# A fused attention and expert block: the lead into attention reordered, row maxima copied straight into the stack, maxima 44 blocks ahead instead of 48

## What was changed

The six copies of heads 2 and 3 of the first stack are issued by ScalarE's queue instead of SyncE's, and so are those of heads 0 and 1 of the second stack. The ones rows of the third stack are set later, after the weights of group 2 are split. The four projections of group 1 are given to TensorE in halves of four and three matmuls behind items 3 to 10 of the lead, instead of whole behind items 2, 5, 8 and 11. The rows of maxima no longer go through a scratch tensor in HBM (two stores, a wait, four loads) but in eight copies from the split tiles into the stack, with a semaphore for each pair of heads. `AHEAD` is 44 instead of 48.

```diff
--- before.py
+++ after.py
@@ -473,15 +473,15 @@
         pool.tensor_tensor(self.parts[:, (self.Q_LO, self.K_LO)[a], half], self.proj_f[:, u % 2],
                            f32(self.parts[:, (self.Q_HI, self.K_HI)[a], half]), ALU.subtract).then_inc(self.parts_ok, 1)
 
-    def load_stack(self, sp, g):
-        sp.wait_ge(self.parts_ok, self.parts_count(g, 3))
-        sp.wait_ge(self.ones_ok, 2 * min(g + 1, self.STACKS))
+    def load_stack(self, eng, g, some=range(GH)):
+        eng.wait_ge(self.parts_ok, self.parts_count(g, 3))
+        eng.wait_ge(self.ones_ok, 2 * min(g + 1, self.STACKS))
         kinds = (slice(self.Q_HI, self.K_HI + 1), slice(self.Q_HI, self.K_LO + 1, 2), slice(self.Q_LO, self.K_HI + 1, 2))
-        for h in range(GH):
+        for h in some:
             for q, kind in enumerate(kinds):
                 row = (h % 2) * self.BLOCK + q * HD
-                sp.dma_start(f32(self.stacks[g % self.STACKS][row:row + HD, h // 2]).rearrange("p a b n -> p a (b n)"),
-                             f32(self.parts[h * HP:h * HP + HD, kind]).rearrange("p a b n -> p a (b n)"))\
+                eng.dma_start(f32(self.stacks[g % self.STACKS][row:row + HD, h // 2]).rearrange("p a b n -> p a (b n)"),
+                              f32(self.parts[h * HP:h * HP + HD, kind]).rearrange("p a b n -> p a (b n)"))\
                   .then_inc(self.stack_ld[h], 16)
 
 
@@ -575,7 +575,7 @@
                           .then_inc(bias_ld, 16)
             sp.wait_ge(w_split, 4)
             load_group_weights(sp, w_qkv, wqk_raw, w_ld, 1)
-            heads.load_stack(sp, 0)
+            heads.load_stack(sp, 0, (0, 1))
 
         @block.gpsimd
         def _(pool):
@@ -654,6 +654,7 @@
                     heads.whole(act, 0, u, mod_ps[u % 2])
 
             rounds((5, high_part), (3, remainder), (0, normalise), extra=first_group)
+            heads.load_stack(act, 0, (2, 3))
 
         @block.vector
         def _(dve):
@@ -807,7 +808,7 @@
 BLOCKS = 2 * GH * QT
 PAIR_BLOCKS = 2
 S_BANKS = 3
-AHEAD = 48
+AHEAD = 44
 RATE = 4
 PROJ_AT = (1, 4, 7, 10)
 UNITS = len(PROJ_AT)
@@ -884,7 +885,6 @@
         o_sb = sb(ctx, "o_sb", [P, 2, HALF])
         rsum = sb(ctx, "rsum", [P, 2, QT * GH])
         o_norm = sb(ctx, "o_norm", [P, 2, QT * GH, HD])
-        rows_dram = nc.dram_tensor("rows_scratch", (GG, 2, 2, 2, PAIRS * QT, P), F32, kind="Internal").ap()
         late.tail_buffers(sb, ctx)
 
         s_ps = [pb(ctx, f"s_ps{i}", [P, HALF]) for i in range(S_BANKS)]
@@ -896,8 +896,7 @@
         max_free = sem(ctx, "max_free")
         rowmax_ok = sem(ctx, "rowmax_ok")
         rows_step = sem(ctx, "rows_step")
-        rows_ld = [sem(ctx, f"rows_ld{i}") for i in range(2)]
-        rows_st = [sem(ctx, f"rows_st{i}") for i in range(2)]
+        rows_ld = [[sem(ctx, f"rows_ld{i}_{j}") for j in range(PAIRS)] for i in range(2)]
         slot_mm = sem(ctx, "slot_mm")
         slot_free = sem(ctx, "slot_free")
         pv_free = sem(ctx, "pv_free")
@@ -928,16 +927,15 @@
             def load_rows_of_max(g, half):
 
                 sp.wait_ge(max_free, 2 + plan.rows_at[2 * g + half] + 1)
-                for part, rows in enumerate((rows_hi, rows_lo)):
-                    sp.dma_start(rows_dram[g, half, part].rearrange("a b n -> (a b) n"), f32(rows[:, half]))\
-                      .then_inc(rows_st[half], 16)
-                sp.wait_ge(rows_st[half], 32 * (g + 1))
-                for part in range(2):
-                    for hh in range(2):
-                        row = hh * heads.BLOCK + heads.MAX_ROW + part
-                        sp.dma_start(f32(stack[g % heads.STACKS][row:row + 1, :, 0, half]),
-                                     rows_dram[g, half, part, hh].rearrange("(a j t) n -> a j (t n)", a=1, j=PAIRS))\
-                          .then_inc(rows_ld[half], 16)
+                for j in range(PAIRS):
+                    for part, rows in enumerate((rows_hi, rows_lo)):
+                        for hh in range(2):
+                            row = hh * heads.BLOCK + heads.MAX_ROW + part
+                            r = slice((hh * PAIRS + j) * QT, (hh * PAIRS + j + 1) * QT)
+                            sp.dma_start(f32(stack[g % heads.STACKS][row:row + 1, j, 0, half])
+                                         .rearrange("a (t n) -> a t n", t=QT),
+                                         f32(rows[r, half]))\
+                              .then_inc(rows_ld[half][j], 16)
 
             def store(g, half):
                 sp.wait_ge(max_free, 2 + plan.out_at[2 * g + half] + 1)
@@ -947,7 +945,7 @@
 
             load_w(2)
             load_rows_of_max(0, 0)
-            load_stack(1)
+            heads.load_stack(sp, 1, (2, 3))
             for g in range(GG):
                 load_w(g + 3)
                 if g >= 1:
@@ -1007,13 +1005,14 @@
                 nc.gpsimd.tensor_tensor(heads.parts[:, lo, half], heads.proj_f[:, u % 2],
                                         f32(heads.parts[:, hi, half]), ALU.subtract).then_inc(parts_ok, 1)
 
-            heads.ones_rows(pool, 2)
             split_w(1)
             late.clear_bias_rows(nc.gpsimd)
             for g in range(1, GG):
                 for u in range(UNITS):
                     parts(g, u)
                 split_w(g + 1)
+                if g == 1:
+                    heads.ones_rows(pool, 2)
                 if g - 2 == 1:
                     late.split_expert_biases(nc.gpsimd)
                 if 1 <= g - 2 < 1 + H // C:
@@ -1051,6 +1050,7 @@
 
             for u in range(UNITS):
                 project(1, u)
+            heads.load_stack(act, 1, (0, 1))
             for g in range(GG):
                 for st in range(STEPS):
                     for h in range(GH):
@@ -1084,7 +1084,8 @@
                 bank = max_bank(n)
                 dve.wait_ge(max_mm, n + 1)
                 if g >= 1:
-                    dve.wait_ge(rows_ld[half], 64 * g)
+                    for j in range(PAIRS):
+                        dve.wait_ge(rows_ld[half][j], 64 * g)
                 nc.vector.tensor_copy(rows_hi[:, half], bank[0:GH * QT, 0:P]).then_inc(rows_step, 1)
                 dve.wait_ge(rows_step, turn + 1)
                 nc.vector.tensor_tensor(rows_lo[:, half], bank[0:GH * QT, 0:P], f32(rows_hi[:, half]),
@@ -1167,7 +1168,7 @@
             def scores(g, st, j):
                 half, kt, s = st // KT, st % KT, g % heads.STACKS
                 if kt == 0:
-                    pe.wait_ge(rows_ld[half], 64 * (g + 1))
+                    pe.wait_ge(rows_ld[half][j], 64 * (g + 1))
                 for hh in range(2):
                     k = score_item(g, st, 2 * j + hh)
                     pe.wait_ge(slot_free, k + 1)
@@ -1192,8 +1193,9 @@
 
             for i, it in enumerate(plan.lead):
                 item(*it)
-                if i in (2, 5, 8, 11):
-                    project(1, i // 3, slice(0, len(PRODUCTS)))
+                if 3 <= i < 3 + 2 * UNITS:
+                    unit, second = divmod(i - 3, 2)
+                    project(1, unit, slice(4, len(PRODUCTS)) if second else slice(0, 4))
             for g in range(GG):
                 for st in range(STEPS):
                     items = plan.steps[STEPS * g + st]
```

## The computation

```python
def _L0_cond_ref(x, c, ...):          # x (2, 1024, 288), c (2, 288), 16 heads of 18
    mod = jax.nn.silu(c) @ w_adaln + b_adaln
    sh_msa, sc_msa, g_msa, sh_mlp, sc_mlp, g_mlp = jnp.split(mod, 6, axis=-1)
    h = _modulate(_ln(x), sh_msa, sc_msa)
    qkv = (h @ w_qkv + b_qkv).reshape(B, N, 3, nh, hd).transpose(2, 0, 3, 1, 4)
    q, k, v = (qkv[0], qkv[1], qkv[2])
    attn = jax.nn.softmax(jnp.einsum('bhqd,bhkd->bhqk', q, k) * hd ** (-0.5), axis=-1)
    o = jnp.einsum('bhqk,bhkd->bhqd', attn, v).transpose(0, 2, 1, 3).reshape(B, N, C)
    o = o @ w_proj + b_proj
    x = x + g_msa[:, None, :] * o
    xf = _modulate(_ln(x), sh_mlp, sc_mlp).reshape(-1, C)
    topk_logits, topk_idx = jax.lax.top_k(xf @ w_gate, 2)      # of 4 experts
    gates = jax.nn.softmax(topk_logits, axis=-1)
    cw = jnp.sum(jax.nn.one_hot(topk_idx, 4) * gates[..., None], axis=1)
    hmid = jax.nn.gelu(jnp.einsum('tc,ech->eth', xf, w1) + b1[:, None, :], approximate=True)
    eo = jnp.einsum('eth,ehc->etc', hmid, w2) + b2[:, None, :]
    moe = jnp.einsum('te,etc->tc', cw, eo).reshape(B, N, C)
    return x + g_mlp[:, None, :] * moe
```

## The kernel as it stood

| what | value |
|---|---|
| time, median of 3 runs | 940.77 us (940.33 to 941.25) |
| the profiled execution | 942.98 us, span 941.2 us |
| mean granted TensorE clock | 0.944 |
| busy: PE / DVE / ACT / POOL | 826.1 / 567.9 / 476.2 / 339.6 us |
| granted clock, 72 to 74 us / 74 to 90 us / 92 to 104 us | 0.99 / 0.50 / 1.00 |
| granted clock, 106 to 118 us / 120 to 130 us | 0.50 / 1.00 |
| last ScalarE instruction of setup | starts at 63.32 us, 0.48 us |
| last TensorE instruction of setup | ends at 69.95 us |
| TensorE busy, 200 to 300 us | 94.74 of 100 us |
| TensorE and ScalarE busy, 500 to 510 us (no maxima left) | 8.08 and 7.51 of 10 us |

### One profiled run, no edit

The page is one execution under the profiler, slowest core; times in us unless marked ns, Lnnn a source line. Parts: engine busy times, 40 slices in busy tenths (PEclk is TensorE's granted clock), DMA queues, the critical chain, the costliest instruction groups (busy, mean ns, idle before and its releaser), DMA issues. The chain is left out here.

```text
span 941.2 us, 15218 instructions
## 1 busy us (share of the span) xinstructions
PE 826.1 (88%) x5111; PEld 552.4 (59%) x5111; DVE 567.9 (60%) x994; ACT 476.2 (51%) x975; POOL 339.6 (36%) x339
## 2 busy tenths in 40 slices
PE   4895699999999999999988796269999999999995
PEld 3693333333333343333332474169999999999995
DVE  3774977778777877778870295815445434434432
ACT  0450167666676767667767465344334333333331
POOL 6544212131122213110742068166555444444432
PEclk9796799999999999999999797579999999999998
DMA  8012120424131130303212296144332222222221
GB/s 220 11 44 43 25 65 8 93 90 92 24 68 40 44 71 15 79 12 84 78 53 70 74 283 193 53 127 101 77 65 37 39 46 38 38 46 39 39 35 20
DMA packets 56384, 62.98 MB, mean 67 GB/s; under 512 B 24184, under 2 KB 50662, under 8 KB 55736
## 3 DMA queue, kind: packets, MB, share of 16 engines
q1 hardware_dynamic: 47304, 49.30, 20.2%
q0 software_dynamic: 8400, 12.12, 7.8%
q10 hardware_dynamic: 608, 0.59, 0.2%
HBM read 33.87 MB, written 15.73 MB: 53 GB/s over the span
## 5 line engine op out<-in xcount | busy, mean ns | idle before, releaser
L1074 DVE TENSOR_REDUCE negmax<-m_ps 128x2 f32<-128x1024 f32 x256 | 306.6, 1221 | 74.1 <-PE m_ps L1142 73.8
L1043 ACT ACTIVATE probs<-s_ps 128x512 f32<-128x512 f32 x512 | 269.8, 602 | 105.5 <-PE s_ps L1175 105.4
L1175 PE MATMUL s_ps<-stack 56*128 56x512 f32 x512 | 161.7, 476 | 21.3 <-ACT probs L1043 21.3
L1175 PEld LDWEIGHTS s_ps<-stack 56*128 56x128 f32 x512 | 65.4, 185 | 182.3 <-ACT probs L1043 154.9
L1142 PE MATMUL m_ps<-stack 54*128 54x512 f32 x512 | 136.8, 452 | 15.2 <-DVE negmax L1074 7.9
L1189 PE MATMUL o_ps<-probs,v_aug 128*19 128x512 f32 x1024 | 136.5, 605 | 6.3 <-ACT o_sb L1050 5.1
L2015 PE MATMUL gate_bank<-weights,ht_hi 128*128 x630 | 127.1, 296 | 0.4 <-DVE ht_lo L1911 0.4
L1991 PE MATMUL h_ps<-weights,xt_hi 128*128 x525 | 115.1, 350 | 4.7 <-DVE xt_hi L1904 4.7
L1005 POOL CAST parts<-proj_f 128x512 fp32r<-128x512 f32 x28 | 17.1, 610 | 262.0 <-ACT proj_f L1035 129.3
L1689 POOL DMA_INDIRECT out<-res,ido x35 | 56.9, 1627 | 140.2 <-DVE res L1933 140.2
L1737 ACT CAST ht_hi<-ht_ps 128x384 fp32r<-128x384 f32 x105 | 43.6, 488 | 119.1 <-PE ht_ps L2002 119.1
(11 more groups left out here) (214 smaller groups left out, 1111.7 us busy)
## 6 DMA issues: line engine op xcount, KB each, us to landing
stack<-parts SPq DMA_DIRECT2D x96, 144.0 KB
w_raw<-in_L_cond_w SPq DMA_DIRECT2D x9, 432.0 KB
w_raw<-in_L_cond_w SPq DMA_DIRECT2D x9, 384.0 KB
xn_scratch<-h SPq DMA_DIRECT2D x16, 192.0 KB, 3.8
x_in<-in_x SPq DMA_DIRECT2D x4, 576.0 KB, 9.6
o_scratch<-o_norm SPq DMA_DIRECT2D x16, 144.0 KB, 2.4
o_in<-o_scratch SPq DMA_DIRECT2D x16, 144.0 KB, 2.5
xr<-in_x SPq DMA_DIRECT2D x16, 144.0 KB, 2.9
```

The costliest lines, as they stand in the source:

```text
L1043: nc.scalar.activation(probs[:, st % 2, h], s_ps[k % S_BANKS][:], ACT.Exp, scale=SCALE)\
L1074: nc.vector.tensor_reduce(negmax[:, half, first:first + count], m_ps[n % 2][:], AX.X, ALU.max, negate=True)\
L1175: nc.tensor.matmul(s_ps[k % S_BANKS][:], stack[s][r, j, 1, kt // QT, (kt % QT) * P:(kt % QT + 1) * P], stack[s][r, j, 0, half], start=True ...
```

## Timing with the edit

The edit saved 0.55% of the run time.

| | before | after |
|---|---|---|
| median | 941.1 us (20 runs, 937.98 to 955.16) | 936.87 us (20 runs, 930.23 to 943.21) |
| span of the profiled execution | 941.2 us | 934.1 us |
| mean granted TensorE clock of that execution | 0.944 | 0.941 |

The ratio is 0.9945 with a 95% interval of 0.9921 to 0.9969: faster, by 3 to 7 us. The spread is part of the result: the changed kernel's runs lie over 13 us, and the fastest (930 to 935 us) have a mean granted clock of 0.939 to 0.946 where those above 940 us have 0.928 to 0.930. The ratio leaves out executions more than 1.5% above a kernel's fastest; the kernel before has such, near 953 us, and the changed kernel has none.

The account below looks back on a forecast made before the run. Between setup and the steady attention steps, the order of issue was taken to be exposed: 3.9 + 5 + 2.3 - 1 - 2 = 8.2 us won, giving 932.5 us, range 926 to 938.5.

Parts of the forecast that it names:

- Two queues for the first stack: Between setup and attention: six copies per queue instead of twelve on SyncE, maxima begin near 71.7 us, 3.9 us won.
- The lead: First maxima to the sixteenth item's end: no 2.98 us wait for weights, projections in halves fit better; 5 us won.
- The 21 us forecast for the full clock: Items from first maxima to the sixteenth's end: some 21 us at full clock against 28.6; at half clock saving near 1.
- Four blocks fewer ahead: Before the first scores: two fewer items of 1.14 us, row copies to the stack come in time; 2.3 us won.
- Payback in the steps: Attention steps: two items return as about 1 us of TensorE work; row stalls over fifteen turns cost about 2 us.
- The slack: Later attention turns: some 4.4 us left for eight row-copy issues of 4.8 us, so 0 to 0.5 us stall each.

## Afterwards

### Why the prediction held in its direction and its range, and which steps missed

The forecast was 932.5 us, 8.2 us less, with a range of 926 to 938.5. Measured were 936.87 us, some 4 to 5 us less, half of the forecast.

**The main cause.** The change brings the first score matmul forward, and attention behind it keeps its length (414.4 us in the kernel before, 413.9 after). From the first issue of a stack copy to the first scores it is 52.3 us before and 43.7 us after: 8.6 us, of which 1.9 are the stack copies on two queues, 4.5 the stretch from the first maxima to the row reduce (the lead), and 2.2 from there to the first scores. Some 2 us of it are TensorE's clock and not the work: with unread matmuls put into the last steps of attention of both kernels, the two profiled executions happened to have the same 17.1 us at half clock from just before the lead on, and there the stretch took 52.1 and 45.6 us, 6.6 us less (2.3, 2.0 and 2.3 by the same parts). The medians of that pair were 944.72 and 935.29 us, 9.4 us apart, of which 1.4 us are that the filling cost the kernel before 3.2 us and the changed one 1.8.

**Why the times show half of it.** In part of the executions the last steps of attention run at half clock. Five profiled executions have the changed kernel's last steps as they are (the changed kernel itself, three with one of its parts undone, one with its lead filled). One had 33 us of it in attention and took 11.0 us longer there (424.9 for 413.9 us), two had 18 us and took 5.7 us longer, and two had at most 3.4 us and took no longer; the profiled execution of the kernel before had 3.1. Five of the changed kernel's 20 runs had a mean clock of 0.930 or less, as the one with 33 us had. That this makes up all of the missing 4 us is not shown: without those five the median would be 936.2 us, and how much half clock the other runs held there isn't known.

**Two queues for the first stack, forecast 3.9 us: the queue helped, the size was too large.** It is 1.9 to 2.5 us: issue to first maxima took 12.2 to 12.8 us, and 14.7 with one queue. ScalarE was through with its copies at 70.9 us, near the 70.6 forecast: each took it 1.32 us to issue and not 1.13, but it began 0.9 us sooner. What the forecast left out is when the copies land: it put the maxima 1.1 us behind the last issue, at 71.7, and they began at 73.23. The first item needs heads 0 and 1 alone, whose issuing by SyncE ended at 66.6, and the last of these copies landed at 73.10, 6.5 us later. With one queue, before the change and with it undone, that took 3.8 us (67.1 to 70.8 in the kernel before), and in three more executions with two queues 5.9 to 6.1, with the first maxima 0.13 to 0.14 us behind the landing each time. So the copies of the second queue hold up those that are needed first. The Trainium skill says in "DMA: Bandwidth & Descriptors", under "Issuing engines are not separate DMA queues", that starting transfers from several engines saves only the time to initiate them, usually a small part. The trace agrees on what is saved and shows a case where it was the bound: 13.6 us of issuing on one engine, 6.15 and 7.93 us side by side on two.

**The lead, forecast 5 us: size nearly right (4.5), cause half wrong.** It was put down to the projections in halves. With them whole again the lead was 23.0 us, with 3.4 us at half clock near its start; in three executions with halves it was 22.8 to 24.2, with 7 to 10 us of it. At equal clock that leaves halves perhaps 1 us (an estimate from these leads). The rest is first that the weights are split before the ones rows are set, so TensorE has no wait of 3.0 us (this was not undone alone), and then the clock: leads with some 15 us at half clock took 28.6 us before (28.5 with its last steps filled) and 26.5 after, those with 3 to 10 us at half clock 22.8 to 24.2, and one kept at full clock by unread matmuls 21.2. So about 2 us are the order of the work and the rest is how early the clock returns. The 21 us forecast for the full clock were right; the 5 us were a middle between nearly 8 at full clock and 1 at half, and that the execution also lay between, with 10 us at half clock ahead of its return, was luck.

**Four blocks fewer ahead, forecast 2.3 us: right.** With 48 blocks again the first scores came 2.26 us later behind the row reduce, 9.00 against 6.74 us. The row copies just reach: the first four are issued in 3.8 us, and TensorE waits 0.2 us for the first pair of heads and 0.6 for the second.

**Payback in the steps, forecast 3 us: wrong.** It was argued that two items come back as 1 us of TensorE work and that rows one step later would stall fifteen turns for 2 us. Attention from first scores to its last transposes got 0.5 us shorter, and no later turn waits for a row, although the eight issues take 5.0 us. The slack was miscounted by a step. In the kernel before, four steps of 2.84 us lie between the step that transposes the maxima and the scores that need them, not three; after the change three are left, and from the end of VectorE's split to those scores there are 7.1 us, not 4.4.

**What was missing: the clock behind the lead.** The forecast took the steps and all that follows as fixed. The last steps of attention, with no maxima left, run at 1.00 in one execution and at 0.50 in another with the same program. That the half clock there spreads the times is borne out by filling these steps: the changed kernel's spread fell from 13 to 7 us and its top from 943 to 939 us, over 20 and 12 runs. The Trainium skill says in "TensorE: Matmul & The Clock Gate", under "What's actually happening", that the activity monitor runs freely and does not start with the kernel, so that the same kernel changes level at other points from run to run. The trace agrees that the points move: in the same lead the half clock lasted 10.2 us in one execution and 17.1 in another. The loss of up to 33 us at the end of attention is told by the traces alone.

**How much of the hit was luck.** The errors have opposite signs. The queue was put 1.4 to 2.0 us too high and the clock's loss in the last steps at nothing, while 3 us were charged for the later steps that cost none. The direction rests on a measured cause; that the median stayed inside the range rests in part on these errors offsetting each other.

**Left open.** Why the changed kernel's last steps lose the clock more often than those of the kernel before, whose mean clock was 0.943 to 0.947 in most runs, was not settled. The run-ahead alone is not the reason, since with 48 blocks ahead 4 of 10 runs had clocks of 0.929 or less; the straight row copies were not undone alone. And the kernel before isn't free of it: its runs near 953 us have clocks of 0.923 to 0.926, and in one set of 23 runs eight lay above 946 us.

### What to carry to other kernels

Work that stands between two program blocks or ahead of the first steady step is worth its full time, and the row that ends the wait says which part counts: here issuing on one queue, a wait on another engine's preparation and two items of run-ahead, together 6.6 us at equal clock and 8.6 with what the clock gave. When copies are spread over two queues, look at when those that are needed first land: they can come later than before. Before pricing a stretch where TensorE waits on and off, ask at which clock it will run; a sum from full-clock rows and one from half-clock rows can differ by more than the change is worth. When times of a kernel spread more after a change than before, look at the mean granted clock of each run and compare stretches of the trace as well as medians.

### What the runs showed of the hardware

- A steady pipeline had either clock with the same instructions. With TensorE busy for 2.5 to 3.6 us of each 4 the clock was 1.00 to 520 us in the changed kernel's profiled execution; in the one with 48 blocks ahead it was 0.50 from 495 us on, with no idle stretch of TensorE above 0.7 us in the 35 us before. With one more 512-column matmul for each pair of heads (3.2 to 3.8 us of 4 busy) it was 1.00 to the last scores in both profiled executions.
- Half clock in those steps makes them TensorE's: ScalarE's exponentials, 3.41 us of 4 at full clock, are 2.03 us of 4.
- Filling gaps can turn against its maker. Once the clock had fallen near 96 us, two unread matmuls cost 1.22 us per item and the stretch to the first scores grew from 6.74 to 12.73 us.
- A stack copy of 18 partitions took 1.03 us to issue on SyncE when six were issued, 1.13 when twelve were, and 1.32 on ScalarE beside SyncE. From 62 to 72 us the two queues together moved 150 GB/s, where one moved 118.
- With a second queue's copies beside them, the last copy of the first two heads landed 5.9 to 6.5 us behind the end of its issue; with one queue it was 3.7 to 3.8 us.
